# The output projection of an attention kernel, cut into two halves of 64 queries in column tiles of the array

## The chip, the cores and the metric

The kernel runs on one core of a Trainium2 chip. The time is that of the device in microseconds, for the whole kernel. The core has TensorE (PE in the profile, its weight loads are PEld), VectorE (DVE), ScalarE (ACT), GpSimd (POOL) and SyncE (SP), which issues the transfers. They run side by side and wait for each other on semaphores.

## The reference, cut to what matters

One graph attention layer with 8 heads of 32 over 8 graphs of 2048 nodes, then a residual and a layer norm, all in float32:

```
q, k, v = x @ Wq.T, x @ Wk.T, x @ Wv.T          # x: (8, 2048, 256), split in 8 heads
scores = einsum('bhqd,bhkd->bhqk', q, k) / sqrt(32) + log(adj + 1e-6)
attn = softmax(scores)                          # adj: (8, 2048, 2048)
out = einsum('bhqk,bhkd->bhqd', attn, v)        # back to (8, 2048, 256)
x = layernorm(x + out @ Wo.T + bo)
```

The change touches `out @ Wo.T`.

## The kernel before

**Stages.** A first stage of about 380 us computes q, k and v for all graphs and stores them in DRAM. The attention follows, graph by graph (`attend_batch`, a loop body that holds one graph). A graph has `NC` = 4 chunks of `QC` = 512 queries, and a chunk has `HG` = 2 passes with 4 heads each. A pass has 16 blocks. A block takes two heads and one pair of key tiles of 128 keys: four "slots" x of 128 keys by 512 queries.

**A block on TensorE.** The order is written out by hand in `block_items`. For each block there are:
- scores (L616): keys in rows of the output, queries in columns. Each slot is two matmuls of 64 keys, side by side in column tiles of 64, in one bank; float16.
- the maxima (L600): scores of a later pass with queries in the rows, four heads in four row tiles of 32, 12 matmuls. VectorE reduces them (L850) to the largest score of a query.
- the attention product (L675): four calls in float32, 33 columns wide (32 of v and a one that gives the denominator), two heads in column tiles at rows 0 and 64 of the bank `pvd`. A float32 call is two matmul instructions.

**The other engines.** ScalarE takes exponentials (L750, L745). GpSimd multiplies most of them with the adjacency (L976 in even blocks, L980 in odd ones), VectorE the rest (L835). TensorE's attention product of a block waits for these products (`mul_b`, `mul_a`). Scores are computed `LB` = 2 blocks ahead of the attention product that uses them, and there are 4 buffers for the weights `pw`.

**The projection.** When both passes of a chunk are done, GpSimd divides by the denominators (`attn_scale`, L989), and `attnT` holds the attention output with features in the partitions and queries in the columns. `extra_items` puts one projection item into each of the blocks 12 to 15 of the first pass of the next chunk, one for each tile `t` of 128 queries. An item is `HG` = 2 accumulated calls in float32 (L629), with `attnT` as weights and `woT` of 256 columns as the moving operand. In even blocks it stands behind the first score, in odd blocks at the head. Behind it come the maxima of the block. The four items of the last chunk stand behind everything else (`tail_items`).

Scores and projections share a ring of three banks. Before an item is written, TensorE waits until what stood in the bank has been consumed (`ring_run`, `consumed`): a score by an exponential or by VectorE's product, a projection by VectorE's add. VectorE adds the residual to the projection (L889), takes statistics (L891) and combines them (L894); GpSimd makes the scale and shift (L1006 to L1011) and ScalarE applies them (L755).

Of the kernel before, what the change touches and what calls it, by code (L numbers as in the profile page):

```python
# [25 lines left out]
P = 128  # L26
# [6 lines left out]
B, N, D, H = 8, 2048, 256, 8  # L33
# [5 lines left out]
HG = H // 4  # L39
# [137 lines left out]
def attention_layer(nc, x, adj, wq, wk, wv, wo, bo, out):  # L177
    ctx = ExitStack()
    with ctx:
        def sb(name, shape, dt):  # L180
            return ctx.enter_context(nc.sbuf_tensor(name, shape, dt))
# [13 lines left out]
        woT = sb("woT", [P, DT, D], F32)  # L195
# [19 lines left out]
        attnT = sb("attnT", [P, 2, HG, QC], F32)  # L215
# [314 lines left out]
        def _(pe):  # L530
# [4 lines left out]
            for w in range(4):  # L535
                for k in range(DT):
                    for o in range(DT):
                        mm = nc.tensor.transpose(ps[:, w, k * D + o * P:k * D + (o + 1) * P],
                                                 w_in[:, w, o, k * P:(k + 1) * P], ident[:, :])
# [65 lines left out]
            def score(b, i, x, bank):  # L605

                j, s, w = block_of(i)
                g, kt, h = j % HG, 2 * w + x // 2, 2 * s + x % 2
                if s == 0 and w == 0 and x == 0:
                    pe.wait_ge(mrow_in[j % 2], 64 * (NPASS // 2 * b + j // 2 + 1))  # L610
                    pe.wait_ge(q_ready[j % 2], 48 * (NPASS // 2 * b + j // 2 + 1))
                    if j % NPASS < HG:
                        pe.wait_ge(k_ready[g], 48 * (b + 1 + j // NPASS))
                for half in range(2):
                    keys = slice(kt * P + half * 64, kt * P + half * 64 + 64)
                    mm = nc.tensor.matmul(bank[half * 64:half * 64 + 64, :], kmain[:, g, h, keys],  # L616
                                          qst[:, j % 2, h, :], start=True, stop=True)
                mm.then_inc(st_a if on_vector(i, x) else st_b, 1)

            def ring_item(item, bank, b):  # L620
                kind, k = item[0], item[1]
                if kind == "s":
                    score(b, k, item[2], bank)
                else:
                    t = item[2]
                    if t == 0:
                        pe.wait_ge(attn_done, LEAD + HG * (NC * b + k + 1))
                    for g in range(HG):
                        mm = nc.tensor.matmul(bank[:, 0:D], attnT[:, k % 2, g, t * P:(t + 1) * P], woT[:, g, :],  # L629
                                              start=(g == 0), stop=(g == HG - 1))  # L630
                    mm.then_inc(proj_mm, 1)

            def ring_run(item, held, banks, b):

                bank = banks[item]
                if bank in held:
                    s, value = consumed(held[bank], b)
                    pe.wait_ge(s, value)
                ring_item(item, ps[:, bank, :], b)
                held[bank] = item  # L640
# [414 lines left out]
```

## Time and profile before

| | |
|---|---|
| median of 3 runs | 4169.46 us (4167.44 to 4175.15) |
| the profiled execution | 4170.91 us |
| its span, first to last instruction | 4169.1 us |
| mean granted TensorE clock | 0.986 |
| TensorE matmuls busy | 4027.3 us, 97% |
| GpSimd busy | 3709.7 us, 89% |
| VectorE busy | 3640.2 us, 87% |
| ScalarE busy | 2614.5 us, 63% |

The shares are means over the span. The attention takes up about nine tenths of it. A matmul's busy time runs from its start to the modelled arrival of its last result, so matmuls that follow one another overlap in the profile, and pauses shorter than this tail do not appear as idle time. The distance from the start of one group to the start of the next tells more than the busy time.

### The profile page before, as it was taken

How to read it: one execution, taken by the hardware profiler on the slowest of the kernel's cores; microseconds unless marked ns; L12 is line 12 of the kernel's file. 1: busy time of each engine (PE TensorE's matmuls, PEld its weight loads, DVE VectorE, ACT ScalarE, POOL GpSimd, SP SyncE). 2: the span in 40 equal slices, each digit the busy share in tenths (PEclk: the TensorE clock that was granted, in tenths of full speed). 3: DMA queues.
4: the chain of work that ended last, by engine and by line, in shares of the span. 5: the costliest groups of instructions: out<-in, count | busy, mean ns of one | idle time of the engine just before them, and what ended most of it. 6: DMA issues, size and time to landing. Idle time of an engine off the chain costs nothing.

```text
span 4169.1 us, 95267 instructions
## 1 busy us (share of the span) xinstructions
PE 4027.3 (97%) x30992; PEld 1321.5 (32%) x30992; DVE 3640.2 (87%) x3619; ACT 2614.5 (63%) x4805; POOL 3709.7 (89%) x1259
## 2 busy tenths in 40 slices
PE   8986999999999999999999999999999999999997
PEld 5651232233332333323322333323222333322232
DVE  5558999999998999989998999989998999999992
ACT  3333666666666666666666666666666666666664
POOL 3223999999999999999999999999999999999997
PEclk9996999999999999999999999999999999999999
DMA  8996333553346333543346433553336433553320
GB/s 258 302 301 103 68 70 70 96 95 69 66 86 118 71 69 67 101 93 69 63 83 119 78 64 59 110 98 63 70 79 118 78 58 65 105 102 64 71 47 25
DMA packets 1464267, 395.18 MB, mean 95 GB/s; under 512 B 1280336, under 2 KB 1437136, under 8 KB 1463760
## 3 DMA queue, kind: packets, MB, share of 16 engines
q1 hardware_dynamic: 1463760, 388.87, 44.6%
q8 instruction: 263, 4.31, 0.4%
q14 instruction: 244, 2.00, 0.2%
HBM read 286.39 MB, written 84.41 MB: 89 GB/s over the span
## 4 chain that ended last, share of the span: by engine, by line
PE 42%; POOL 35%; issue 19%; DVE 1%; SPq 1%; ACT 1%; DMA 1%; POOLq 0%; ACTq 0%; DVEq 0%
POOL pw L976 20%; PE ps L675 18%; POOL pw L980 12%; PE ps L616 10%; PE ps L600 7%; PE ps L558 5%; POOL attnT L989 2%; DVE mpart L850 1%; PE ps L629 1%; ACT pw L750 1%; POOL rstd L1009 1%; PE ps L549 1%; SPq L367 0%; DVE adjT L844 0%; SPq L412 0%
## 5 line engine op out<-in xcount | busy, mean ns | idle before, releaser
L850 DVE TENSOR_REDUCE mpart<-ps 128x4 f32<-128x2048 f32 x1024 | 2340.4, 2286 | 233.6 <-PE ps L600 208.5
L976 POOL TENSOR_TENSOR pw<-pw,adjT 128x2048 f32<-128x2048 f32 x512 | 2321.4, 4534 | 226.8 <-ACT pw L750 223.8
L750 ACT ACTIVATE pw<-ps 128x512 f32<-128x512 f32 x3072 | 1667.1, 595 | 1281.0 <-PE ps L616 1281.0
L675 PE MATMUL ps<-pw,vmain 128*33 128x512 f32 x8192 | 1937.9, 594 | 30.7 <-POOL pw L976 27.7
L616 PE MATMUL ps<-qst,kmain 98*64 98x512 f16 x8192 | 1187.8, 387 | 37.5 <-issue 18.2
L980 POOL TENSOR_TENSOR pw<-pw,adjT 128x1024 f32<-128x1024 f32 x512 | 1208.9, 2361 | 1.1 <-ACT pw L750 1.0
L600 PE MATMUL ps<-knat,qnat 32*128 32x512 f16 x12288 | 859.7, 383 | 43.6 <-DVE mpart L850 41.9
L835 DVE TENSOR_TENSOR pw<-ps,adjT 128x512 f32<-128x512 f32 x1024 | 681.7, 666 | 54.7 <-ACT ps L745 54.7
L675 PEld LDWEIGHTS ps<-pw,vmain 128*33 128x33 f32 x8192 | 461.4, 110 | 833.5 <-issue 653.8
L616 PEld LDWEIGHTS ps<-qst,kmain 98*64 98x64 f16 x8192 | 375.6, 108 | 1009.8 <-issue 705.1
L745 ACT ACTIVATE ps<-ps 128x512 f32<-128x512 f32 x1024 | 619.8, 605 | 0.6 <-PE ps L616 0.6
L600 PEld LDWEIGHTS ps<-knat,qnat 32*128 32x128 f16 x12288 | 228.5, 93 | 774.7 <-DVE mpart L850 541.6
L844 DVE STREAM_TRANSPOSE adjT<-adj_nat 128x512 f32<-128x512 f32 x512 | 359.3, 702 | 16.0 <-ACT adj_nat L728 16.0
L728 ACT ACTIVATE adj_nat<-adj_nat 128x1024 f32<-128x1024 f32 x256 | 269.8, 1054 | 60.9 <-DMA adj_nat<-in_adj 40.4
L558 PE MATMUL ps<-adjT 128*128 128x512 f16 (+1 forms) x1536 | 256.4, 327 | 1.7 <-DVE adjT L804 1.7
L997 POOL TENSOR_TENSOR pw<-adjT,bo_b 128x1024 f32<-128x1024 f32 x32 | 75.2, 2351 | 201.3 <-DMA xb_rows<-pw 196.1
L711 ACT ACTIVATE adjT<-ps 128x512 f16<-128x512 f32 x128 | 76.5, 598 | 169.1 <-PE ps L558 169.1
L558 PEld LDWEIGHTS ps<-adjT 128*128 128x128 f16 x1536 | 150.6, 98 | 95.5 <-issue 4.1
L814 DVE SCALAR_TENSOR_TENSOR adjT<-ps,adjT 128x512 f16<-128x512 f32 x128 | 88.6, 692 | 83.2 <-ACT adjT L711 83.2
L629 PE MATMUL ps<-woT,attnT 128*128 128x256 f32 x512 | 146.2, 410 | 10.5 <-POOL attnT L989 10.5
L629 PEld LDWEIGHTS ps<-woT,attnT 128*128 128x128 f32 x512 | 88.6, 192 | 109.6 <-issue 102.2
L871 DVE COPY pvd_s<-ps 97x512 f32<-97x512 f32 x128 | 85.8, 670 | 19.6 <-issue 13.1
(37 smaller groups left out, 636.8 us busy)
## 6 DMA issues: line engine op xcount, KB each, us to landing
adj_nat<-in_adj SPq DMA_DIRECT2D x2048, 64.0 KB, 2.2
qk_parts<-adjT SPq DMA_DIRECT2D x128, 256.0 KB, 2.6
qst<-qk_parts SPq DMA_DIRECT2D x192, 128.0 KB, 2.9
kmain<-qk_parts SPq DMA_DIRECT2D x48, 512.0 KB, 8.7
adjT<-in_x SPq DMA_DIRECT2D x32, 512.0 KB, 5.6
v_rows<-adjT SPq DMA_DIRECT2D x32, 512.0 KB, 3.0
xb_rows<-pw SPq DMA_DIRECT2D x32, 512.0 KB, 4.5
knat<-qk_parts SPq DMA_DIRECT2D x32, 512.0 KB, 4.6
```

The costliest lines, as they stand in the source:

```text
L558: mm = nc.tensor.matmul(out, left[l][k], right[r][k], start=(i == 0 and k == 0), stop=(i == len(pairs) - 1 and k == DT - 1))
L600: mm = nc.tensor.matmul(banks[:, h, :], qnat[rows, k % 2, l, t * P:(t + 1) * P], knat[rows, g, r, kc * 512:(kc + 1) * 512], start=(i == 0) ...
L616: mm = nc.tensor.matmul(bank[half * 64:half * 64 + 64, :], kmain[:, g, h, keys], qst[:, j % 2, h, :], start=True, stop=True)
L629: mm = nc.tensor.matmul(bank[:, 0:D], attnT[:, k % 2, g, t * P:(t + 1) * P], woT[:, g, :], start=(g == 0), stop=(g == HG - 1))
L675: mm = nc.tensor.matmul(pvd[h * 64:h * 64 + VW, :], vmain[:, g, 2 * w + x // 2, 2 * s + h, :], pw[:, i % RB, x, :], start=(w == 0 and x < ...
L745: nc.scalar.activation(bank, bank, ACT.Exp, scale=SCALE).then_inc(exp_a, 1)
L750: nc.scalar.activation(pw[:, i % RB, x, :], bank, ACT.Exp, scale=SCALE).then_inc(exp_b, 1)
L835: nc.vector.tensor_tensor(pw[:, i % RB, x, :], bank, adjT[:, c % 2, 2 * w + 1, :], ALU.mult).then_inc(mul_a, 1)
L844: nc.vector.transpose(adjT[:, cc % 2, kt, :], adj_nat[:, kt // 2 % 2, kt % 2, :]).then_inc(adjt_cp, 1)
L850: nc.vector.tensor_reduce(mpart[:, k % 2, :, t, kc], banks, AX_X, ALU.max).then_inc(max_red, 1)
L976: nc.gpsimd.tensor_tensor(both, both, adjT[:, c % 2, 2 * w:2 * w + 2, :].unsqueeze(2) .to_broadcast([P, 2, 2, QC]), ALU.mult).then_inc(mul ...
L980: nc.gpsimd.tensor_tensor(slot[:, 0:2], slot[:, 0:2], adjT[:, c % 2, 2 * w, :].unsqueeze(1).to_broadcast([P, 2, QC]), ALU.mult).then_inc(m ...
```

## The change

Each of the two accumulated calls of an item is replaced with two. The first takes 64 of the 128 queries as weights and writes rows 0 to 63 of the bank, the second takes the other 64 and writes rows 64 to 127. Moving operand, bank, accumulation flags and the semaphore on the last instruction stay.

```diff
                     for g in range(HG):
-                        mm = nc.tensor.matmul(bank[:, 0:D], attnT[:, k % 2, g, t * P:(t + 1) * P], woT[:, g, :],
-                                              start=(g == 0), stop=(g == HG - 1))
+                        for half in range(2):
+                            rows = slice(half * 64, half * 64 + 64)
+                            mm = nc.tensor.matmul(bank[rows, 0:D], attnT[:, k % 2, g, t * P + half * 64:t * P + half * 64 + 64],
+                                                  woT[:, g, :], start=(g == 0), stop=(g == HG - 1))
                     mm.then_inc(proj_mm, 1)
```

## Rows read from the trace of the kernel before

**Rows 1.** Stretches: window, us, busy by engine (instructions), clock, DMA share, GB/s

```profile
core 0: us, PE busy (x) PEld busy (x) DVE busy (x) ACT busy (x) POOL busy (x), PEclk, DMA share, GB/s
1800.00:2200.00 400.00, 395.51 (x3095) 121.50 (x3092) 369.77 (x365) 265.54 (x489) 382.78 (x129) 1.00 0.39 76
```

**Rows 2.** Waits of TensorE, whole run: us in total, times, longest

```profile
PE ps L600 <- DVE mpart L850: 41.9, 20, 17.0
PE ps L675 <- POOL pw L976: 27.7, 35, 2.5
...
PE ps L616 <- ACT pw L750: 17.5, 68, 0.4
```

**Rows 3.** Groups of instructions by form: busy us, mean ns, idle before

```profile
L675 PEld LDWEIGHTS ps<-pw,vmain 128*33 128x33 f32 x8192 | 461.4, 110 | 833.5 <-issue 653.8 <-POOL pw L976 70.7 <-POOL pw L980 2.6
L616 PEld LDWEIGHTS ps<-qst,kmain 98*64 98x64 f16 x8192 | 375.6, 108 | 1009.8 <-issue 705.1 <-DVE pw L835 126.8 <-ACT pw L750 113.5
...
L629 PE MATMUL ps<-woT,attnT 128*128 128x256 f32 x512 | 146.2, 410 | 10.5 <-POOL attnT L989 10.5
...
L629 PEld LDWEIGHTS ps<-woT,attnT 128*128 128x128 f32 x512 | 88.6, 192 | 109.6 <-issue 102.2
```

**Rows 4.** Timeline of TensorE's matmuls: start, us, line, count, idle before

```profile
1006.71 1.89 PE L675 MATMUL ps<-pw,vmain 128*33 128x512 f32 x8
1008.52 1.13 PE L629 MATMUL ps<-woT,attnT 128*128 128x256 f32 x4
1009.59 0.83 PE L600 MATMUL ps<-knat,qnat 32*128 32x512 f16 x12
1010.34 0.84 PE L616 MATMUL ps<-qst,kmain 98*64 98x512 f16 x6
1011.01 1.89 PE L675 MATMUL ps<-pw,vmain 128*33 128x512 f32 x8
1012.73 0.38 PE L616 MATMUL ps<-qst,kmain 98*64 98x512 f16 x2
1013.05 1.13 PE L629 MATMUL ps<-woT,attnT 128*128 128x256 f32 x4
1014.11 0.83 PE L600 MATMUL ps<-knat,qnat 32*128 32x512 f16 x12
1014.87 0.84 PE L616 MATMUL ps<-qst,kmain 98*64 98x512 f16 x6
1015.97 0.41 PE L616 MATMUL ps<-qst,kmain 98*64 98x512 f16 x2 [0.26 <-ACT pw L750]
...
1022.23 0.60 PE L616 MATMUL ps<-qst,kmain 98*64 98x512 f16 x4
1022.76 0.83 PE L600 MATMUL ps<-knat,qnat 32*128 32x512 f16 x12
...
1059.83 1.91 PE L675 MATMUL ps<-pw,vmain 128*33 128x512 f32 x8 [0.67 <-POOL pw L976]
...
1315.85 1.06 PE L616 MATMUL ps<-qst,kmain 98*64 98x512 f16 x4 [2.33 <-issue]
```

**Rows 5.** The projection's line, 1000 to 1030 us: ns min/median/max, first and last start

```profile
L629 PE MATMUL ps<-woT,attnT x16: 379/379/483, 1003.5 to 1018.8; 128*128 128x256 f32 x16
```

**Rows 6.** Timeline of GpSimd

```profile
1016.97 4.54 POOL L976 TENSOR_TENSOR pw<-pw,adjT 128x2048 f32<-128x2048 f32 x1 [2.65 <-ACT pw L750]
...
1025.13 4.53 POOL L976 TENSOR_TENSOR pw<-pw,adjT 128x2048 f32<-128x2048 f32 x1 [1.31 <-ACT pw L750]
...
1055.25 4.53 POOL L976 TENSOR_TENSOR pw<-pw,adjT 128x2048 f32<-128x2048 f32 x1
```

**Rows 7.** Timeline of VectorE

```profile
1009.69 0.42 DVE L889 TENSOR_TENSOR y<-ps,y 128x256 f32<-128x256 f32 x1 [0.32 <-PE ps L629]
...
1010.77 2.29 DVE L850 TENSOR_REDUCE mpart<-ps 128x4 f32<-128x2048 f32 x1 [0.19 <-DVE stats L891]
...
1014.22 0.42 DVE L889 TENSOR_TENSOR y<-ps,y 128x256 f32<-128x256 f32 x1 [0.47 <-PE ps L629]
```

**Rows 8.** The projection's line in the last items, 4154 to 4162 us

```profile
L629 PE MATMUL ps<-woT,attnT x16: 379/634/764, 4154.4 to 4160.0; 128*128 128x256 f32 x16
```

## The prediction

> **What bounds the kernel now.** I first read the table by stretches. In the steady part TensorE is busy 98.9% of the time at a granted clock of 1.00, that is 2.4 GHz, with GpSimd at 96% and VectorE at 92% [rows 1]. So three engines run close to each other and a saving on one of them counts only where that one ends last. Second came TensorE's own waits: over the whole run it waits 41.9 us for the row maxima on VectorE, 27.7 us for the products on GpSimd and 17.5 us for exponentials [rows 2]. That is about 2% of the span, and these totals do not say where they fall. The timeline says it.
>
> The projection stands in four blocks in a row of every second pass. In these four TensorE has no idle time in front of a projection, and what it waits for in between is 0.26 us for an exponential (once in two blocks, [rows 4], at 1015.97). That exponential belongs to a score product that TensorE issued itself 1.1 us earlier, behind the projection, so the wait moves along with whatever comes before it. GpSimd stands still in the same stretch, 2.65 us before the product at 1016.97 and 1.31 us before the one at 1025.13, both times for exponentials, that is for TensorE's scores [rows 6]. From 1025.13 on it runs without a gap (14 instructions, the last of them the one at 1055.25), and TensorE then waits 0.67 us for it, at 1059.83 [rows 4]. So the chain goes through TensorE in the four projection blocks and the two behind them, and through GpSimd afterwards. Time taken out of the projection comes out of the chain at its full size, as long as GpSimd keeps some of its 4.0 us of idle time there.
>
> **What one projection costs before.** A call of 128 x 128 on float32 is two matmul instructions: 512 of them [rows 3] are 128 projections (32 chunks by 4 query tiles) of 2 calls. A projection can be costed by what it pushes apart. With it, the score pair at 1012.73 is followed by the maxima at 1014.11, 1.38 us later. Without it, four score matmuls (two pairs) at 1022.23 are followed by the maxima at 1022.76, 0.53 us later. One pair lasts 0.22 (three pairs from 1010.34 to 1011.01, 0.67), so a pair before the maxima takes 0.53 - 0.22 = 0.31 to 0.32 and the projection adds 1.38 - 0.32 = 1.06 us [rows 4]. Of this 1.06:
>
> 1. 0.10 is a pause before it. The pair at 1012.73 is followed by the projection 0.32 later, a pair takes 0.22. In the other blocks the attention product at 1006.71 is followed by it 1.81 later, whereas the same product at 1011.01 is followed by scores 1.72 later. So 0.09 to 0.10 lies between column-tiled work and the full-width projection, and nothing lies between scores and attention product, although these change from float16 to float32 and from 98 to 128 rows. What changes at the projection is the width of the tiles, 64 columns to 128.
> 2. 0.10 is the first load of weights. The first matmul of each projection lasts 483 ns and the others 379 [rows 5]: its weights are loaded only when the work ahead has ended, while the other three loads lie beside the matmul before them.
> 3. 0.86 is left for four matmuls of 256 columns, 0.215 each.
>
> **What the change makes of it.** The call becomes four, one for each half and accumulation step, so eight matmul instructions and eight loads a projection, in column tiles of 64. They sit in the shape that scores and attention product have already.
>
> Item 1 goes: 0.096 (the middle of 0.09 and 0.10). The pause behind the projection, before the maxima in row tiles, stays; scores have it too (0.31 against 0.22).
>
> Item 2 goes: 0.104. The load now lies under the pair or the product before it. Its cover is at least 0.22 us of score streaming; a load of 33 or 64 columns lasts 0.11 and the full float32 load of 128 columns 0.19 [rows 3], so even two half loads one behind the other fit. If that cover were gone the 0.104 would be back.
>
> Item 3 has no row of its own: there is no float32 product 64 columns wide and 256 long in the trace. The nearest is the attention product: four calls, eight matmuls of 512 columns in two column tiles, in 1.72 us [rows 4]. Half the length gives 0.86 us for eight of 256. Lower bound: 0.86, since each half must still stream 4 x 256 columns at the rate that all float32 rows have. Upper bound: 1.72, all eight one after the other at 0.215 each. I take 0.86: it has the same type, the same number of instructions, the same two tiles in one bank, and differs in length and in 64 instead of 33 columns.
>
> Twice the instructions cost nothing further: the maxima put 12 matmuls and 12 loads into less than 0.76 us (1009.59 to 1010.34), 32 ns each, and a projection would put 16 into 0.86.
>
> **The sum.** 0.096 + 0.104 = 0.20 us a projection. 124 of the 128 lie in the stretches described: 24.8 us. The last four come after everything else, at the lower clock to begin with; there the first matmul lasts 764 ns against a median of 634 [rows 8], and half the columns to load give 0.1 us at most. Together 24.9 us. The profiled execution took 4170.91 us, its span 4169.1, so it would take 4146.0. It lies 1.45 us above the median of 4169.46, and the same distance below 4146.0 is 4144.5, my forecast.
>
> **Is the cover thick enough?** GpSimd: 4 x 0.20 = 0.8 us a chunk against 4.0 of idle time. VectorE adds the projection to the residual and takes its statistics; it idles 0.32 and 0.47 us before these adds in alternate blocks [rows 7], and after the change 0.12 and 0.27. Should an add come late, the next maxima product still finds its banks free: the reduce starts 1.08 us after the add (1010.77 after 1009.69) and lasts 2.29, together 3.4 of the 4.5 us to the next add. Nothing new waits: no semaphore is added, and the one increment stays on the last matmul.
>
> **Rivals.**
>
> A. In order. If matmuls start strictly in program order, two passes of the first half come before the first pass of the second half, and eight instructions need five slots of 0.215 and not four: +0.215 - 0.20 = +0.015 us a projection, 4171.3. For it: the order of the four calls. Against it: the attention product has the same order and shows four slots (0.43 x 4 = 1.72; five would be 2.15). Chance 5%. The Trainium skill, page "TensorE: Matmul & The Clock Gate", section "Part 3: Packing small matmuls", states such an order for the starts of matmuls; the row disagrees with it.
>
> B. The halves do not run side by side, for instance because both stream the same rows of woT or write one bank. Then a projection needs 1.72 - 0.86 = 0.86 us more and saves 0.20: +0.66 x 128 = 84 us, 4254. It decides as soon as over 0.20 us of the overlap is lost. Against it: the two halves of a score share their moving operand and bank as well and run in 0.22 for two. Chance 4%.
>
> C. VectorE takes over. If each add came 0.1 us late and TensorE felt it, half the gain would go: 4157. For it: 0.12 us is thin. Against it: TensorE waits for it only a block later. Chance 9%.
>
> D. The pause stays, because float32 of 64 columns counts as a different setting, and only half of item 2 goes: 0.05 x 124 = 6.4 us, 4163. Against it: float32 of 33 columns does not. Chance 4%.
>
> E. The loads are not covered. If each of the four slots showed a load of half of item 2, 0.05 us, this would add 0.20 a projection and leave no gain, 4169.5; at 0.104 each it would be 0.21 a projection slower, 4196. Against it: the attention product's eight matmuls fill their 1.72 us at 0.43 a pair with loads of 0.11 us inside. The same page and section of the Trainium skill says that a load of weights overlaps running matmuls only when its row group differs, and the halves share theirs; by it the sum is E's, by the trace's rows it is 4144.5. Chance 2%.
>
> **How the numbers follow.** The forecast has 76%. Its own spread is that of the runs (4167.44 to 4175.15) and of the stops at the change from one batch to the next, where TensorE has once 2.33 us with nothing to do that the trace explains (at 1315.85, [rows 4]) and these can fall otherwise: 4137 to 4152. C is taken into the range, which gives 4136 to 4160 and leaves out D, A, E and B (15%). About 0.2%, 8.3 us, is what a measurement of this kernel can tell from no change. Faster by more: the forecast and C, 85%. Within: A, D and E, 11%. Slower: B, 4%.
>
> **What the new profile should show.** 1024 projection matmuls. The projection starts 0.22 us after a score pair and 1.72 after an attention product, and the maxima 0.96 after its start, where it was 1.06. The first of its matmuls is as long as the others. The blocks with a projection shrink by 0.20 each, all others keep their length. VectorE's idle time before the adds falls to about 0.12 and 0.27, GpSimd's at the places of 1016.97 and 1025.13 by 0.4 (two projections lie ahead of it) and 0.2 (one). Wrong I would be if the eight matmuls took over 0.86 us or if a wait for VectorE or GpSimd grew by what TensorE saved.

## Result and the profile after

The changed kernel takes 4146.25 us (median of 4 runs, 4144.41 to 4148.49) against 4169.08 before (median of 4 as well; with three of them it was 4169.46). The ratio is 0.9944 with an interval of 0.9931 to 0.9956: 22.8 us faster, and between 18 and 29 by the interval. The forecast was 4144.5 us, a gain of 24.9 us. A second series of both kernels gave 4144.30 against 4169.18, a gain of 24.9 us.

The forms of the projection in the changed kernel (its line is now L631; busy us, mean ns, idle before):

```profile
L631 PE MATMUL ps<-woT,attnT 128*64 128x256 f32 x1024 | 132.8, 382 | 10.3 <-POOL attnT L991 10.3
L631 PEld LDWEIGHTS ps<-woT,attnT 128*64 128x64 f32 x1024 | 72.6, 138 | 93.5 <-issue 69.2
```

Twice the instructions of [rows 3] have 13 us less busy time. That is not where the gain is read, since ends are modelled; the starts tell it. TensorE's timeline at the same place of the program as [rows 4] (the attention product is L677 now):

```profile
1005.28 1.89 PE L677 MATMUL ps<-pw,vmain 128*33 128x512 f32 x8
1006.99 1.03 PE L631 MATMUL ps<-woT,attnT 128*64 128x256 f32 x8
1007.96 0.83 PE L600 MATMUL ps<-knat,qnat 32*128 32x512 f16 x12
...
1009.38 1.89 PE L677 MATMUL ps<-pw,vmain 128*33 128x512 f32 x8
1011.10 0.39 PE L616 MATMUL ps<-qst,kmain 98*64 98x512 f16 x2
1011.32 1.03 PE L631 MATMUL ps<-woT,attnT 128*64 128x256 f32 x8
1012.29 0.83 PE L600 MATMUL ps<-knat,qnat 32*128 32x512 f16 x12
```

The projection starts 0.22 us after the score pair (1011.10 to 1011.32), where it was 0.32, and 1.71 after the attention product, where it was 1.81. The maxima start 0.97 after the projection, where it was 1.06 to 1.07. From one attention product to the next, this block lasts 4.10 us (1005.28 to 1009.38) against 4.30 (1006.71 to 1011.01 in [rows 4]).

No matmul of a projection is longer than the others any more, where [rows 5] had one of 483 ns in each (ns min/median/max, 1000 to 1030 us):

```profile
L631 PEld LDWEIGHTS ps<-woT,attnT x32: 134/137/139, 1002.0 to 1016.5; 128*64 128x64 f32 x32
L631 PE MATMUL ps<-woT,attnT x32: 377/379/380, 1002.2 to 1016.8; 128*64 128x256 f32 x32
```

The idle time of the other engines shrank by what was forecast. GpSimd's idle time of 2.65 and 1.31 us [rows 6] is 2.25 and 1.11, and VectorE's 0.47 [rows 7] is 0.27. Where VectorE had 0.32, so little is left that the view no longer lists it. GpSimd's and VectorE's timelines:

```profile
1015.14 4.54 POOL L978 TENSOR_TENSOR pw<-pw,adjT 128x2048 f32<-128x2048 f32 x1 [2.25 <-ACT pw L752]
...
1023.11 4.54 POOL L978 TENSOR_TENSOR pw<-pw,adjT 128x2048 f32<-128x2048 f32 x1 [1.11 <-ACT pw L752]
```

```profile
1008.08 0.42 DVE L891 TENSOR_TENSOR y<-ps,y 128x256 f32<-128x256 f32 x1
...
1012.40 0.42 DVE L891 TENSOR_TENSOR y<-ps,y 128x256 f32<-128x256 f32 x1 [0.27 <-PE ps L631]
```

TensorE's waits hardly changed (us in total, times, longest; [rows 2] before). The one for VectorE has 1.3 us more (43.2 against 41.9), the one for GpSimd 1.5 less (26.2 against 27.7):

```profile
PE ps L600 <- DVE mpart L852: 43.2, 21, 17.6
PE ps L677 <- POOL pw L978: 26.2, 33, 2.0
PE ps L616 <- issue: 18.9, 6, 7.2
PE ps L616 <- ACT pw L752: 17.2, 67, 0.3
```

### The profile page after: what moved, and what is told of

Its sections match the earlier page's. It is cut to its first block, busy times and chain, and to the rows that moved or that the text cites. A ratio compares the mean times of both kernels' runs of the same rounds, so it can differ in the third digit from the quotient of the medians.

```text
span 4144.5 us, 96291 instructions
## 1 busy us (share of the span) xinstructions
PE 4001.7 (97%) x31504; PEld 1307.1 (32%) x31504; DVE 3637.7 (88%) x3619; ACT 2613.4 (63%) x4805; POOL 3708.3 (89%) x1259
## 4 chain that ended last, share of the span: by engine, by line
PE 49%; POOL 30%; issue 15%; DVE 1%; SPq 1%; ACT 1%; DMA 1%; POOLq 0%; ACTq 0%; DVEq 0%
PE ps L677 22%; POOL pw L978 17%; PE ps L616 11%; POOL pw L982 11%; PE ps L600 9%; PE ps L558 6%; POOL attnT L991 2%; PE ps L631 1%; ACT pw L752 1%; DVE mpart L852 1%; SPq L367 1%; PE ps L549 1%; POOL rstd L1011 1%; DVE adjT L846 0%; DMA rden<-rscr 0%
## 5 line engine op out<-in xcount | busy, mean ns | idle before, releaser
L677 PE MATMUL ps<-pw,vmain 128*33 128x512 f32 x8192 | 1938.7, 594 | 29.3 <-POOL pw L978 26.2
L616 PE MATMUL ps<-qst,kmain 98*64 98x512 f16 x8192 | 1187.6, 387 | 38.1 <-issue 18.9
L600 PE MATMUL ps<-knat,qnat 32*128 32x512 f16 x12288 | 858.9, 382 | 45.2 <-DVE mpart L852 43.2
L677 PEld LDWEIGHTS ps<-pw,vmain 128*33 128x33 f32 x8192 | 461.7, 110 | 832.1 <-issue 655.2
L631 PE MATMUL ps<-woT,attnT 128*64 128x256 f32 x1024 | 132.8, 382 | 10.3 <-POOL attnT L991 10.3
L631 PEld LDWEIGHTS ps<-woT,attnT 128*64 128x64 f32 x1024 | 72.6, 138 | 93.5 <-issue 69.2
```

The source lines that it names most:

```text
L600: mm = nc.tensor.matmul(banks[:, h, :], qnat[rows, k % 2, l, t * P:(t + 1) * P], knat[rows, g, r, kc * 512:(kc + 1) * 512], start=(i == 0) ...
L677: mm = nc.tensor.matmul(pvd[h * 64:h * 64 + VW, :], vmain[:, g, 2 * w + x // 2, 2 * s + h, :], pw[:, i % RB, x, :], start=(w == 0 and x < ...
```

## Experiments

### Is it the change of width?

Half of the change is undone: the first accumulation step in halves, the second in full width.

```diff
-                        for half in range(2):
-                            rows = slice(half * 64, half * 64 + 64)
+                        for half in range(2 if g == 0 else 1):
+                            rows = slice(half * 64, half * 64 + 64) if g == 0 else slice(0, P)
```

> The first accumulation step of a projection is two products of 64 queries, the second is one of 128 again. My theory: the gain is one change of tile width and one uncovered load a projection. Here both only move into the middle of the item: two slots of 0.215, pause 0.10, load 0.10, two slots, so blocks of 5.19 and 4.31 us as before the change, and 4169 us. Rival, the halves themselves are cheaper (smaller loads, or calls that overlap better): half of them are left, so half of the gain, 4157 us, blocks about 5.09 and 4.21.

Measured: 4185.44 us (4184.83 to 4188.19), ratio 1.0041 (1.0027 to 1.0055). It is slower than both kernels, which neither theory had forecast. Its projection blocks do what my theory said:

```profile
1005.56 1.89 PE L677 MATMUL ps<-pw,vmain 128*33 128x512 f32 x8
1007.27 1.23 PE L631 MATMUL ps<-woT,attnT 128*64 128x256 f32 x6
1008.44 0.83 PE L600 MATMUL ps<-knat,qnat 32*128 32x512 f16 x12
...
1009.86 1.89 PE L677 MATMUL ps<-pw,vmain 128*33 128x512 f32 x8
1011.58 0.39 PE L616 MATMUL ps<-qst,kmain 98*64 98x512 f16 x2
1011.80 1.23 PE L631 MATMUL ps<-woT,attnT 128*64 128x256 f32 x6
1012.96 0.83 PE L600 MATMUL ps<-knat,qnat 32*128 32x512 f16 x12
```

No pause stands before the projection (0.22), but from its start to the maxima it is 1.16 and not 0.97: pause and uncovered load moved into its middle. The single starts show them there: the last pair of halves starts at 1012.02, and the first matmul of full width 0.31 later, where a slot is 0.215. This matmul lasts 483 ns again. The block is 4.30 us, and score pair to maxima 1.38, both as in [rows 4]. So the halves by themselves gain nothing, and it is the change of width that costs. The other 16 us lie elsewhere; the last group of experiments finds them.

The other way to test it is a third width, four products of 32 queries:

```diff
-                        for half in range(2):
-                            rows = slice(half * 64, half * 64 + 64)
+                        for part in range(4):
+                            rows = slice(part * 32, part * 32 + 32)
```

> Four products of 32 queries in column tiles of 32 in place of two of 64. My theory: what costs the pause is a change of the tile width, and 32 is again another width than the scores' and attention product's 64. The pause of 0.10 comes back, the first load (a quarter of the columns) shows at most 0.05: 0.10 to 0.15 of the 0.20 a projection is lost, 4159 to 4165 us, and the distance from a score pair to the projection is 0.31 and not 0.22. Rival, any column tiling in the same columns is one setting and only the full width is another: 4146 us, distance 0.22. If four tiles do not run side by side the time goes far above 4169.

Measured: 4169.80 us (4167.27 to 4175.99), ratio 1.0002 (0.9993 to 1.0011). The gain is gone.

```profile
1007.32 1.89 PE L678 MATMUL ps<-pw,vmain 128*33 128x512 f32 x8
1009.14 1.07 PE L631 MATMUL ps<-woT,attnT 128*32 128x256 f32 x16
1010.14 0.83 PE L600 MATMUL ps<-knat,qnat 32*128 32x512 f16 x12
...
1011.57 1.89 PE L678 MATMUL ps<-pw,vmain 128*33 128x512 f32 x8
1013.29 0.39 PE L616 MATMUL ps<-qst,kmain 98*64 98x512 f16 x2
1013.60 0.64 PE L631 MATMUL ps<-woT,attnT 128*32 128x256 f32 x8
```

```profile
L631 PE MATMUL ps<-woT,attnT x64: 379/379/403, 1004.2 to 1019.2; 128*32 128x256 f32 x64
```

The pause is back (0.31 behind the score pair, 1.82 behind the attention product) and the load shows with 24 ns (403 against 379). All four tiles run side by side: 16 matmuls in the room of four slots. In this block 0.15 of the 0.20 us is lost (4.25 against 4.10), which makes 4163 to 4165 us in sum; I had allowed for up to 4165. The rest lies at the jumps of the loop, which the last group of experiments is about: in the profiled execution (4175.61 us) the five chunks with a jump take 29.7 us more than the same number without, against 18.2 us in the changed kernel.

### In which order do column tiles start their work?

```diff
-                    for g in range(HG):
-                        for half in range(2):
-                            rows = slice(half * 64, half * 64 + 64)
+                    for half in range(2):
+                        rows = slice(half * 64, half * 64 + 64)
+                        for g in range(HG):
```

> The same four calls, with both accumulation steps of the first half ahead of both of the second. In the order of the change the passes come as a a b b a a b b, here as a a a a b b b b. Theory one, each column tile takes its next matmul as soon as that tile is free, however far behind in the program it stands: still four slots of 0.215, 4146 us. Theory two, starts follow the program order strictly: a1 to a4 alone, b1 beside a4, seven slots, +0.645 us a projection, blocks of 5.64 and 4.75, 4226 us. Theory three, it looks ahead only a few instructions: in between.

Measured: 4153.51 us (4152.69 to 4154.82), ratio 0.9962 (0.9949 to 0.9975).

```profile
1011.65 0.38 PE L616 MATMUL ps<-qst,kmain 98*64 98x512 f16 x2
1011.87 1.08 PE L631 MATMUL ps<-woT,attnT 128*64 128x256 f32 x8
1012.89 0.83 PE L600 MATMUL ps<-knat,qnat 32*128 32x512 f16 x12
```

```profile
L631 PE MATMUL ps<-woT,attnT x32: 377/379/431, 1002.7 to 1017.4; 128*64 128x256 f32 x32
```

From the start of the projection to the maxima it is 1.02 us, against 0.97 in the change's order and 1.61 if seven slots were needed. So the second half does not wait for the four matmuls of the first that precede it in the program: its first one starts 0.005 us after the first half's first (1011.873 and 1011.878). From there on it is 0.05 late. Its first matmul lasts 431 ns and not 379, because its weights begin to load only at 1011.877; in the changed kernel both first loads lie under the score pair (1011.105 and 1011.108). 0.052 x 124 is 6.4 us, and 7.3 are measured (9.2 against the second series). The trace lists the starts but not the place of an instruction in the program, which I take from the kernel's text. This settles rival A, which the starts of the changed kernel already spoke against (0.97 to the maxima, 1.18 if five slots were needed). The Trainium skill, page "TensorE: Matmul & The Clock Gate", section "Part 3: Packing small matmuls", says that matmuls start strictly in program order. Across column tiles this run does not agree with it.

### How thick is the cover?

The second accumulation step is left out, so this kernel's output is made of half of the features:

```diff
-                    for g in range(HG):
+                    for g in range(1):
```

> Leaves out the second accumulation step of the projection (the output uses half of the features), so two slots of 0.215 a projection instead of four. My theory: TensorE sets the end of these blocks and VectorE and GpSimd have room: 0.43 us x 124 less, blocks of 4.57 and 3.68 us, about 4091 us. Rival, VectorE is the next bound there (4.65 and 4.06 us of its own work from one add to the next, 8.7 for two blocks against 8.25): only 0.39 of the 0.86 us come out of each two blocks, 4122 us, and TensorE waits for reduces in the projection blocks.

Measured: 4112.22 us (4109.31 to 4114.29), ratio 0.9861 (0.9846 to 0.9876). It lies between the theories, nearer to the rival: of the 53 us that TensorE has less to do, 34 came out. The timeline of TensorE, and under it that of VectorE:

```profile
1004.27 0.60 PE L631 MATMUL ps<-woT,attnT 128*64 128x256 f32 x4
1005.04 0.82 PE L600 MATMUL ps<-knat,qnat 32*128 32x512 f16 x12 [0.17 <-DVE mpart L852]
...
1013.51 0.82 PE L600 MATMUL ps<-knat,qnat 32*128 32x512 f16 x12 [0.38 <-DVE mpart L852]
```

```profile
1005.50 0.17 DVE L896 BATCH_NORM_AGGREGATE mv<-stats 128x2 f32<-128x6 f32 x1
1005.58 0.39 DVE L891 TENSOR_TENSOR y<-ps,y 128x256 f32<-128x256 f32 x1
1006.01 0.43 DVE L893 BATCH_NORM_STATS2 stats<-y 128x6 f32<-128x256 f32 x1
1006.63 2.29 DVE L852 TENSOR_REDUCE mpart<-ps 128x4 f32<-128x2048 f32 x1 [0.19 <-DVE stats L893]
```

VectorE has no idle time before its adds now, and TensorE waits for the reduce that would free the banks of the maxima (57.1 us in 69 waits over the run, against 43.2 in 21). The room of about 0.4 us in two blocks that the change left is used up here, and the rest of the saving turns into this wait. This is rival C, and it begins just beyond the change.

It begins there only inside the loop. The first graph stands ahead of the loop, and there VectorE starts the reduce 0.52 us after the start of the statistics, and not 0.62:

```profile
656.32 0.43 DVE L893 BATCH_NORM_STATS2 stats<-y 128x6 f32<-128x256 f32 x1
656.84 2.29 DVE L852 TENSOR_REDUCE mpart<-ps 128x4 f32<-128x2048 f32 x1
```

Between 640 and 842 us, where the loop begins, TensorE's list of waits has none for VectorE, and a chunk there lasts 114.8 to 115.0 us, against 115.5 to 115.7 in the loop and 116.5 in the changed kernel. So nearly all of the 1.72 us a chunk came out in the first graph, and only about 0.9 in the loop. What makes the loop's reduce start 0.10 later is not shown.

### A better place for the projection

In an even block the projection takes one of the three banks of the ring, and the fourth score waits for an exponential (at 1015.97 in [rows 4]). I moved the four projections of a chunk to odd blocks, once with halves, once in full width, with the normalisation two blocks later:

```diff
-PROJ_AT = 12
-NORM_AT = (4, 6, 8, 12)
+PROJ_AT = ((0, 11), (0, 13), (0, 15), (1, 1))
+NORM_AT = (6, 8, 10, 12)
...
-    if g == 0 and PROJ_AT <= u < PROJ_AT + QT and not (first and c == 0):
-        items.append(("proj", c - 1, u - PROJ_AT))
+    if (g, u) in PROJ_AT and not (first and c == 0):
+        items.append(("proj", c - 1, PROJ_AT.index((g, u))))
...
-                    if g == 1 and u == 1 and not (first and c == 0):
+                    if g == 1 and u == 3 and not (first and c == 0):
```

> The change, and the four projections of a chunk placed in odd blocks alone (11, 13, 15 of the first pass and 1 of the second; the scalars and the normalisation of the rows go two blocks later). In an even block the fourth score waits 0.45 us for a bank because the projection takes one of three in the ring; in an odd block it does not. My theory: TensorE sets the end there, so 2 x 0.45 us a chunk come out, 28 us: 4118 us. Rival, GpSimd or VectorE takes over, since the chain is already theirs for half of the chunk and the pair of blocks then has only 0.1 us left on VectorE: 4146 us or anything between.

> The same placement with the projection in full width as before the change. My theory: the two effects add, pause and load cost 0.20 us x 124 again: 4169 - 28 = 4141 us. Rival, VectorE or GpSimd sets the end in this placement: then the difference to the halves shrinks to nothing.

> The changed kernel once more, in the same call as the two placements, to compare with: 4146 us.

Measured: with halves 4126.89 us (4123.84 to 4128.69), ratio 0.9896 (0.9881 to 0.9911). In full width 4146.04 (4144.45 to 4149.98), ratio 0.9943 (0.9929 to 0.9956). The changed kernel again 4144.30 (4143.54 to 4146.54). The placement gives 17 us with halves and 23 in full width, and not 28; the halves give 19 in this placement and not 25. The even block is clean (from 996.52 to 1000.20, 3.68 us), but the next one shows VectorE:

```profile
1004.31 1.89 PE L677 MATMUL ps<-pw,vmain 128*33 128x512 f32 x8
1006.03 0.60 PE L616 MATMUL ps<-qst,kmain 98*64 98x512 f16 x4
1006.66 0.83 PE L600 MATMUL ps<-knat,qnat 32*128 32x512 f16 x12
...
1008.09 1.89 PE L677 MATMUL ps<-pw,vmain 128*33 128x512 f32 x8
```

From the four score matmuls to the maxima it is 0.63 us here and 0.53 in [rows 4] (1022.23 to 1022.76), and the block lasts 3.78. The 0.10 is VectorE's: its reduce of the block before runs from 1004.32 to 1006.61, and the maxima that need its banks start at 1006.66. In the same placement with the loop written out (below) the reduce starts 0.52 after the statistics and not 0.62, and these maxima come after 0.53 again. Summed over all blocks with four score matmuls ahead of the maxima from 560 to 4040 us, what exceeds 0.53 is 8.8 us in the looped trace and 0.4 in the other.

### Where the 16 us of the mixed kernel are

TensorE's waits of the mixed kernel name one entry that grew, against 18.9 us in 6 pieces in the changed kernel:

```profile
PE ps L616 <- issue: 25.6, 11, 7.2
```

They stand where the loop over the graphs jumps back. Before and after the change TensorE stands still once at each of the five jumps (1315.85 in [rows 4] is the first), in the mixed kernel twice. Its second stop is 1.6 to 2.1 us at three jumps and 0.3 at the other two. The first jump:

```profile
1310.43 1.89 PE L677 MATMUL ps<-pw,vmain 128*33 128x512 f32 x8
1314.73 0.62 PE L616 MATMUL ps<-qst,kmain 98*64 98x512 f16 x4 [2.42 <-issue]
...
1318.09 1.49 PE L616 MATMUL ps<-qst,kmain 98*64 98x512 f16 x5 [1.64 <-issue]
1319.07 3.93 PE L677 MATMUL ps<-pw,vmain 128*33 128x512 f32 x8
```

The attention product behind the second stop takes 3.93 us instead of 1.89: it runs at 1.2 GHz (the granted clock from 1319 to 1323 us is 0.50). The stretch from 1311 to 1326 us in the mixed kernel, in the kernel before, and in the kernel before with the loop written out (the granted clock is the third number from the end; in the kernel before it is 0.89 at four of the jumps and 1.00 at the fifth, in the mixed kernel 0.77 at all five):

```profile
1311.00:1326.00 15.00, 10.94 (x64) 3.59 (x60) 8.18 (x7) 5.01 (x10) 10.07 (x4) 0.77 0.42 80
```

```profile
1311.00:1326.00 15.00, 12.68 (x94) 3.69 (x92) 10.45 (x10) 6.90 (x13) 12.08 (x4) 0.89 0.40 74
```

```profile
1311.00:1326.00 15.00, 15.00 (x128) 4.43 (x122) 14.31 (x14) 9.82 (x19) 15.00 (x5) 1.00 0.66 143
```

The third kernel is one of four with this edit:

```diff
-            with engine.Fori(1, B - 1) as b:
+            for b in range(1, B - 1):
                 body(b, False, False)
```

> The kernel before, with the loop over the six middle graphs written out, so no engine jumps back. At the five changes of graph inside the loop TensorE stands still 2.3 to 3.3 us and runs at the half clock after it; at the first and the last change, which are no jumps, it does not. If the jump is the cause, about 20 us go (16 in the last chunk of a graph and 4 in the first of the next): 4149 us. If the loads of the next graph are the cause, nothing changes: 4169 us.

> The changed kernel with the same loop written out. If the jump is the cause of the stops, about 18 us go: 4128 us, and the distance to the kernel before without the loop is the 24.3 us that the projection blocks alone give (31 chunks x 0.78). If not: 4146 us.

> The mixed kernel (first step in halves, second in full width) with the loop written out. With the loop it was 16 us slower than the kernel before although its projection blocks lasted the same. If its longer stops at the jump (two half-clock windows instead of one or none) are the reason, it is as fast as the kernel before without the loop, 4149 us within 2; if the mixture itself costs something that the blocks do not show, it stays about 16 us behind it, 4165 us.

> The changed kernel with the projections in odd blocks and the loop written out. If the three effects add: 4127 - 18 = 4109 us. If GpSimd or VectorE take part of it back: up to 4115 us.

| loop written out | median of 4 or 5, us | range | ratio to the kernel before (interval) |
|---|---|---|---|
| kernel before | 4152.14 | 4150.21 to 4154.42 | 0.9957 (0.9943 to 0.9971) |
| changed kernel | 4128.04 | 4126.37 to 4130.46 | 0.9898 (0.9883 to 0.9913) |
| mixed | 4152.21 | 4150.11 to 4156.45 | 0.9957 (0.9943 to 0.9970) |
| odd blocks | 4103.40 | 4102.71 to 4106.71 | 0.9840 (0.9826 to 0.9853) |

The mixed kernel now equals the kernel before: their medians differ by 0.1 us, with runs that spread over 4 to 6. Its 16 us were the stops at the jump and nothing of the projection. The looped traces say the same: a chunk without a jump lasts 117.3 us in both kernels, and the five with one take 34.3 us more in sum in the mixed kernel, 19.6 in the kernel before. The changed kernel is 24.1 us ahead of the kernel before. In all four without a jump there is one entry for issue before a score, the one of 7.3 us before the first score of the attention.

The kernels with the loop hold a control for this: at the first and the last change of graph, which are no jumps, TensorE does not stop. The trace of the kernel before also has the branch itself, at the loop's line:

```profile
L298 PEldq COMPARE_BRANCH  x6: 83/3876/4471, 1311.6 to 3677.7; - x6
```

On TensorE it lasts 3.4 to 4.5 us at the five jumps and 0.08 us the sixth time, where the loop ends; on ScalarE, GpSimd, VectorE and SyncE it never takes over 0.07 us. In the mixed kernel it lasts about as long (3.8 to 4.5 us), and the second stop comes behind it. What the branch waits for stays open, and so does why the mixed kernel stops a second time.

The fastest kernel has halves, odd blocks and no jump: 4103.4 us, 1.6% under the kernel before. It beat its forecast of 4109 to 4115. Without the loop the placement gives 24.6 us (4128.04 to 4103.40) where it gave 17.4 with it, and VectorE's 8.8 us of late maxima are all but gone there (0.4). The 3 us still missing of 28 are about as much as TensorE waits longer for GpSimd's products (30.8 against 27.7 us); that this is the cause is not shown.

## Why the prediction was right

**Item 1, the pause, and item 2, the first load** (0.096 and 0.104 us): both went, and nothing else did. The start of the projection moved forward by 0.10 and that of the maxima behind it by another 0.09 to 0.10 (1.06 to 0.97), the block shrank by 0.20. It holds for the whole run: from the first projection of a chunk to that of the next it is 117.3 us before and 116.5 after wherever no jump lies between, 0.80 for four projections. The mixed kernel brings both back in the middle of the item, and a width of 32 brings back the pause. The cause is shown from both sides.

**Item 3** (0.86 us for eight matmuls): 0.97 from the start to the maxima, less the pause of 0.10 behind, leaves 0.87. The row of the attention product was the right one to take it from. Rival B falls with it.

**The sum.** 24.9 forecast; 22.8 and 24.9 measured in two series, 24.1 without the jumps. A difference of 2 us between series is inside the interval (18 to 29). The traces show where such differences come from: the first score of the attention starts at 373.1 us before the change, and at 375.5 and 373.3 in two executions of the changed kernel, and single stops at the jumps last 1.7 to 2.7 us. So the agreement to the tenth in the second series is luck; 0.20 us a projection is not.

**The tail.** The forecast was 0.1 us, and this term came out too small: the last four projections took 4.6 us from first to last start where they took 5.6 [rows 8]:

```profile
L631 PE MATMUL ps<-woT,attnT x32: 379/380/689, 4130.5 to 4135.1; 128*64 128x256 f32 x32
```

The median is 380 ns and was 634, so most of them ran at 2.4 GHz this time. The clock rose 2.8 us after the first of them started, where it was 4.7 before. Nothing of the change is known to do this, and I count the gain as luck.

**Rivals.** A fell by the order experiment, which is a sharper test than the argument I had. B, D and E fell with the first profile: eight matmuls in four slots, no pause ahead of them, and 138 ns loads that are nowhere to be seen between starts. C did not come about, but the reason for 9% was sound: little was left, and with another 0.43 us less a projection VectorE stops TensorE in the looped graphs. My counter-argument, that TensorE waits for it only a block later, was too weak: the lateness adds up over the four blocks, and the largest wait (0.38 us at 1013.51) stands in the block behind them.

**What I had not priced.** I took the stops between graphs for a spread. They are a cost of 16 to 18 us, in the kernel before and in the changed one, that belongs to the loop's jump, and how large it is depends on the code in the loop. A change without any effect on its own stage can lose 16 us there, as the mixed kernel did.

## What to carry to other kernels

Look at the distance between the starts of neighbouring groups on TensorE, not at its busy time. Here each change of the tile shape cost 0.09 to 0.10 us and a float32 load of 128 columns behind it another 0.10, both hidden in a share of 97%. Try to give a small product between others their tile width, even if that doubles its instructions, and let the program alternate between the halves. Before a change of 0.2 to 0.5% is judged in a looped kernel, compare the stage itself in the trace, or write the loop out: this alone moved the time by 16 to 33 us.

## What the runs showed of the hardware beyond that

- Each column tile of TensorE took its matmuls in its own order here. Four matmuls of one tile ahead of four of the other in the program ran side by side, with 0.05 us of delay for the second tile.
- A jump back of the loop stopped TensorE for 1.7 to 2.7 us of listed idle time in the kernel before and the changed one, its branch instruction lasting 3.4 to 4.5 us, and in the mixed kernel a second time for 0.3 to 2.1 us. The granted clock over the 15 us around it was 0.89 or 1.00 with one stop, 0.77 with two, and 1.00 with the loop written out.
- Inside the loop VectorE started the reduce 0.62 us after the statistics, in the graph ahead of the loop and with the loop written out 0.52 us.
- Four column tiles of 32 and two of 64 streamed at the same rate: from the start of a projection to the maxima it is 1.00 us for 16 matmuls of 256 columns and 0.97 for eight, the pause behind them included.
